# Down products of the last two jobs with the tokens as stationary operand

### What does this kernel compute?

```python
x = x + 0.5 * ffn(layernorm(x))      # first expert layer
x = x + attention(layernorm(x))      # 16 heads of 8, learned relative positions, reach 99
x = x + 0.5 * ffn(layernorm(x))      # second expert layer

def ffn(xt):                         # D 128, E 8 experts, hidden 352, the shared one 192
    scores = softmax(xt @ gate_w.T)
    topk_w, topk_i = top_k(scores, 2)
    comb = zeros((T, E)).at[arange(T)[:, None], topk_i].add(topk_w)
    for e in range(E):
        y = y + comb[:, e:e+1] * ((silu(xt @ w1[e]) * (xt @ w3[e])) @ w2[e])
    return y + (silu(xt @ sw1) * (xt @ sw3)) @ sw2
```

### What does the change do?

In jobs 1 and 2 a down product is done per tile of 128 tokens, with the hidden rows of that tile as stationary operand and w2 (128 columns) as moving one, so that the sum is token by channel. Job 1's sum starts from x, put into bank 4 by a product with the identity, and is not drained, transposed or added: the norms of the own tiles and xb (now on VectorE, ahead of the projections) read bank 4. In job 2 the second tile's sum goes to bank 7; each is added to x straight from its bank, and the second tile's store is issued by ScalarE. The six warm transposes among job 1's last down products go, and all eight late relative products stand behind them. Small products of job 2 rotate over two banks and not three.

```diff
@@ -199,7 +199,7 @@
                       ("low", n + 3)]
-            steps += {0: [("v", 1), ("warm", 8, COOL_BANK)], 1: [("fill", 1)], 2: [("xb",)]}.get(g, [])
+            steps += {0: [("v", 1), ("warm", 8, COOL_BANK)], 1: [("fill", 1)]}.get(g, [])
         for half in range(2):
@@ -242,19 +242,16 @@
     put(*[(end + 7 + m // 2, ("piece", m)) for m in range(PAIRS)])
-    for i in range(2 * NU, 2 * NU + DOWN_LAG):
-        rounds[i].append(("warm", 1, DOT_BANK, 2 * NU - 3))
     steps += sum(rounds, [])
-    steps += [("drain", 1)] + [("piece", m) for m in range(PAIRS, PAIRS + 2)] + [("back", 1)]
-    steps += [("piece", m) for m in range(PAIRS + 2, 2 * PAIRS)]
+    steps += [("piece", m) for m in range(PAIRS, 2 * PAIRS)]
     for n, t in ((3, 0), (4, 1)):
-        steps += [("add", 1, t), ("stat", n, t), ("variance", n), ("rsqrt", n)]
-    steps += [("scale", 3), ("scale", 4), ("proj", "halo"), ("v", 0), ("warm", 3, DOT_BANK), ("turned", 1), ("pick", "halo", 0),
+        steps += [("stat", n, t), ("variance", n), ("rsqrt", n)]
+    steps += [("scale", 3), ("scale", 4), ("proj", "halo"), ("v", 0), ("xb",), ("warm", 3, DOT_BANK), ("turned", 1), ("pick", "halo", 0),
               ("proj", "k"), ("proj", "q"), ("pick", "halo", 1), ("warm", 3, DOT_BANK)]
...
     steps += head_steps()
-    return steps + sum(ffn_rounds(2), []) + [("drain", 2), ("back", 2)] + [("add", 2, t) for t in JOBS[2]]
+    return steps + sum(ffn_rounds(2), []) + [("add", 2, t) for t in JOBS[2]]
@@ -271,10 +268,13 @@
+LAST_Y_BANK = 7
 ALONE = sum(step in MISC for step in STEPS[:STEPS.index(("up", 1, 2))])
-MISC_AT = [MISC_BANK + (MISC_BANKS - 1 if i < ALONE else (i - ALONE) % MISC_BANKS) for i in range(len(MISC))]
+LATE = MISC.index(("flip", 6))
+MISC_AT = [MISC_BANK + (MISC_BANKS - 1 if i < ALONE else (i - ALONE) % MISC_BANKS if i < LATE else (i - LATE) % 2) for i in range(len(MISC))]
@@ -302,6 +302,11 @@
+def y_at(j, i):
+    return (LAST_Y_BANK, 0) if j == NJOBS - 1 and i else (Y_BANK, i * D)
@@ -417,6 +422,7 @@
         s_turned_lines, s_lines = sem("s_turned_lines"), sem("s_lines")
+        s_first = sem("s_first_tile")
         s_lines_out = [sem(f"s_lines_out{j}") for j in range(NJOBS)]
@@ -470,6 +476,15 @@
+        def tile_out(eng, t):
+            eng.wait_ge(s_add, len(ADDS) - len(OWN) + t + 1)
+            eng.dma_start(out_d[t * P:(t + 1) * P, :], x[:, t, :]).then_inc(s_out, 16)
+        def normed(n, t):
+            return bank[:, Y_BANK, t * D:(t + 1) * D] if n in (3, 4) else x[:, t, :]
@@ -606,9 +621,7 @@
                 shares_in(sp, 2, group)
-            for t in OWN:
-                sp.wait_ge(s_add, len(ADDS) - len(OWN) + t + 1)
-                sp.dma_start(out_d[t * P:(t + 1) * P, :], x[:, t, :]).then_inc(s_out, 16)
+            tile_out(sp, 0)
             sp.wait_ge(s_out, 16 * len(OWN))
@@ -677,10 +690,6 @@
                     fill(*i)
-                if kind == "xb":
-                    pool.wait_ge(s_wide, 16)
-                    pool.wait_ge(s_add, len(JOBS[0]) + len(JOBS[1]))
-                    nc.gpsimd.tensor_tensor(xb[:], x[:, 0:QT, :], bp.unsqueeze(1).broadcast_to([P, QT, D]), ALU.add).then_inc(s_xb, 1)
                 if kind == "low" and i[0] % 2:
@@ -690,11 +699,13 @@
                     dve.wait_ge(s_x[n], 16)
-                if n in (2, 3, 4):
-                    dve.wait_ge(s_add, ADDS.index(("add", min(n - 2, 1), t)) + 1)
+                if n == 2:
+                    dve.wait_ge(s_add, ADDS.index(("add", 0, t)) + 1)
+                if n in (3, 4):
+                    dve.wait_ge(s_y, unit_number(2, 0))
                 if n >= 5:
                     dve.wait_ge(s_x2, t + 1)
-                nc.vector.bn_stats(stats[:, n, i, :], x[:, t, :]).then_inc(s_stats, 1)
+                nc.vector.bn_stats(stats[:, n, i, :], normed(n, t)).then_inc(s_stats, 1)
@@ -711,8 +722,15 @@
                 for i, t in enumerate(NORMS[n]):
-                    nc.vector.tensor_scalar(xn[:, n % 2, i, :], x[:, t, :], mv[:, n, i, 0:1], rstd[:, n, i:i + 1],
+                    nc.vector.tensor_scalar(xn[:, n % 2, i, :], normed(n, t), mv[:, n, i, 0:1], rstd[:, n, i:i + 1],
                                             ALU.subtract, ALU.mult).then_inc(s_xn, 1)
+            def xb_of():
+                dve.wait_ge(s_wide, 16)
+                dve.wait_ge(s_y, unit_number(2, 0))
+                nc.vector.tensor_tensor(xb[:], bank[:, Y_BANK, 0:QT * D].rearrange("p (t d) -> p t d", t=QT),
+                                        bp.unsqueeze(1).broadcast_to([P, QT, D]), ALU.add).then_inc(s_xb, 1)
@@ -790,9 +808,16 @@
                 i = JOBS[j].index(t)
-                dve.wait_ge(s_back, j + 1)
-                nc.vector.tensor_tensor(x[0:m, t, :], bank[0:m, misc_bank("back", j), i * D:(i + 1) * D], x[0:m, t, :],
-                                        ALU.add).then_inc(s_add, 1)
+                if j == 0:
+                    dve.wait_ge(s_back, 1)
+                    b, c = misc_bank("back", 0), i * D
+                else:
+                    b, c = y_at(j, i)
+                    if j == NJOBS - 1 and i == 0:
+                        dve.wait_ge(s_first, 1)
+                    else:
+                        dve.wait_ge(s_y, unit_number(j + 1, 0))
+                nc.vector.tensor_tensor(x[0:m, t, :], bank[0:m, b, c:c + D], x[0:m, t, :], ALU.add).then_inc(s_add, 1)
@@ -893,7 +918,7 @@
             steps = {"low_part": low_weights, "stat": stat, "variance": variance, "scale": scale, "flip_low": flip, "gating": gating,
-                     "hidden": hidden, "add": add, "proj": proj, "pick": pick, "piece": piece, "relr": relr_steps, "v": values, "score": score, "low": low, "onorm": onorm, "inverse": inverse, "share": share, "oadd": oproj}
+                     "hidden": hidden, "add": add, "proj": proj, "pick": pick, "piece": piece, "relr": relr_steps, "v": values, "xb": xb_of, "score": score, "low": low, "onorm": onorm, "inverse": inverse, "share": share, "oadd": oproj}
             for kind, *i in STEPS:
@@ -1049,6 +1074,7 @@
                     steps[kind](*i)
+            tile_out(act, 1)
@@ -1145,9 +1171,14 @@
                     pe.wait_ge(s_w2[part_starts.index(u)], 16)
+                if j == 1 and u == 0:
+                    pe.wait_ge(s_yT, 1)
+                    pe.wait_ge(s_x[1], 16)
+                    mm(bank[:, Y_BANK, 0:w], ident[:], x[:, 0:HALO_TILE, :], start=True, stop=False)
+                if j == 2 and u == 0:
+                    pe.wait_ge(s_xb, 1)
                 if j and u == 0:
-                    pe.wait_ge(s_yT, j)
                     pe.wait_ge(s_xnT, FLIPS[j])
@@ -1155,8 +1186,16 @@
                     hidden = gc[0:m, (weighed(n) - 1) % GC_RING, 0:w]
-                mm(bank[:, Y_BANK, 0:w], w2[0:m, u, :], hidden, start=(u == 0),
-                   stop=(u == NU - 1)).then_inc(s_y, 1)
+                if j == 0:
+                    mm(bank[:, Y_BANK, 0:w], w2[0:m, u, :], hidden, start=(u == 0), stop=(u == NU - 1)).then_inc(s_y, 1)
+                else:
+                    for i in range(len(JOBS[j])):
+                        b, c = y_at(j, i)
+                        ins = mm(bank[:, b, c:c + D], hidden[:, i * P:(i + 1) * P], w2[0:m, u, :], start=(u == 0 and j == NJOBS - 1),
+                                 stop=(u == NU - 1 and (j == NJOBS - 1 or i > 0)))
+                        if j == NJOBS - 1 and u == NU - 1 and i == 0:
+                            ins.then_inc(s_first, 1)
+                    ins.then_inc(s_y, 1)
@@ -1241,7 +1280,7 @@
                 if n == 0:
-                    pe.wait_ge(s_yT, 2)
+                    pe.wait_ge(s_xb, 1)
                 if n == 1:
```

### What does the profiler show before the change?

One profiled execution on the slowest core, in us unless ns is written; L12 is line 12 of the kernel. 1 busy time (PEld: TensorE's weight loads), 2 busy tenths in 40 slices (PEclk: granted clock), 3 DMA queues, 4 the chain that ended last, 5 costly groups with the idle time before them and its releaser, 6 DMA issues.

```text
span 158.5 us, 3289 instructions; the slowest of 8 cores (157.4 to 158.5 us)
## 1 busy us (share of the span) xinstructions
PE 149.8 (95%) x1064; PEld 125.3 (79%) x1064; DVE 90.3 (57%) x283; ACT 86.8 (55%) x220; POOL 84.1 (53%) x114
## 2 busy tenths in 40 slices
PE   7989999999999998999999999999999899999991
PEld 7778788888878887899985686567777799999960
DVE  0639765766998359345332579888844393334321
ACT  3285575586553753576434638646794455443510
POOL 4653599899646957417670205644320107568550
PEclk9999999999999999999999999999999999999999
DMA  3899996530000059918899999930000000400001
GB/s 85 212 301 291 318 351 216 98 90 4 2 0 0 5 170 284 207 43 270 152 254 318 326 179 201 309 147 4 0 2 4 0 0 8 132 0 0 4 0 33
DMA packets 14756, 19.90 MB, mean 126 GB/s; under 512 B 860, under 2 KB 11924, under 8 KB 14612
## 3 DMA queue, kind: packets, MB, share of 16 engines
q1 hardware_dynamic: 14740, 19.69, 45.1%
HBM read 14.16 MB, written 5.53 MB: 124 GB/s over the span
## 4 chain that ended last, share of the span: by engine, by line
PE 81%; DVE 7%; ACT 5%; issue 2%; DMA 2%; POOL 1%; DVEq 0%; POOLq 0%; ACTq 0%
PE bank L1158 22%; PE bank L1116 12%; PE bank L1120 11%; PE bank L1117 11%; PE bank L1251 7%; PE bank L1275 5%; DVE xn L714 2%; DMA x<-x_in 2%; PE bank L1135 2%; PE bank L1238 2%; ACT band L1013 2%; PE bank L1192 2%; PE bank L1217 1%; PE bank L1193 1%; POOL rstd L636 1%
## 5 line engine op out<-in xcount | busy, mean ns | idle before, releaser
L649 POOL TENSOR_TENSOR g<-g,weight 128x256 f32<-128x256 f32 (+1 forms) x66 | 53.8, 832 | 30.0 <-DVE g L788 10.9
L1116 PE MATMUL bank<-xhi,w_hi 128*128 128x256 f32 (+1 forms) x144 | 54.6, 379 | 1.4 <-ACT xhi L911 1.0
L932 ACT ACTIVATE th<-bank 128x256 f32<-128x256 f32 (+1 forms) x72 | 29.7, 412 | 37.8 <-PE bank L1120 36.4
L788 DVE TENSOR_TENSOR g<-th,bank 128x256 f32<-128x256 f32 (+1 forms) x66 | 29.5, 453 | 33.9 <-ACT th L932 31.9
L1158 PE MATMUL bank<-g,w 128*128 128x256 f32 (+1 forms) x144 | 46.2, 411 | 0.0
L1120 PE MATMUL bank<-xlo,w_hi 128*128 128x256 f32 (+1 forms) x144 | 42.7, 296 | 0.0
L1117 PE MATMUL bank<-xhi,w_lo 128*128 128x256 f32 (+1 forms) x144 | 42.6, 296 | 0.0
L1116 PEld LDWEIGHTS bank<-xhi,w_hi 128*128 128x128 f32 x144 | 26.8, 186 | 6.6 <-issue 1.6
L1117 PEld LDWEIGHTS bank<-xhi,w_lo 128*128 128x128 f32 x144 | 26.9, 187 | 3.2 <-issue 0.2
L1120 PEld LDWEIGHTS bank<-xlo,w_hi 128*128 128x128 f32 x144 | 26.8, 186 | 0.3 <-DVE xlo L720 0.3
L1158 PEld LDWEIGHTS bank<-g,w 128*128 128x128 f32 x144 | 22.7, 189 | 1.7 <-issue 0.6
(11 more groups left out here) (120 smaller groups left out, 203.6 us busy)
## 6 DMA issues: line engine op xcount, KB each, us to landing
band<-rel_rows SPq DMA_DIRECT2D x8, 656.0 KB, 9.5
rel_rows<-band SPq DMA_DIRECT2D x8, 400.0 KB, 4.7
rel_rows<-band SPq DMA_DIRECT2D x2, 1024.0 KB, 10.8
band<-w_in SPq DMA_DIRECT2D x4, 384.0 KB, 7.7
sc<-pick_in SPq DMA_DIRECT2D x1, 1024.0 KB, 14.6
weight<-shares SPq DMA_DIRECT2D x2, 512.0 KB, 5.3
w<-w_in SPq DMA_DIRECT2D x2, 384.0 KB, 10.1
weight<-shares SPq DMA_DIRECT2D x1, 712.0 KB, 6.6
```

The lines of the kernel that those rows point to most:

```text
L649: nc.gpsimd.tensor_tensor(gc[0:m, at, 0:w], g[0:m, n % G_RING, 0:w], weight[0:m, UNITS[u][0][0], 0:w], ALU.mult).then_inc(s_gc, 1)
L788: nc.vector.tensor_tensor(to, th[0:m, n % TH_RING, 0:w], h3, ALU.mult).then_inc(s_g, 1)
L932: nc.scalar.activation(th[0:m, n % TH_RING, 0:w], bank[0:m, b1, c1:c1 + w], ACT.Silu).then_inc(s_th, 1)
L1116: mm(out, hi_w[:, cols], hi_x, start=True, stop=False)
```

### What were the times without the change?

| | before |
|---|---|
| median of 3 runs | 160.46 us |
| the profiled execution's own time | 160.49 us |
| its span, slowest core (all 8: 157.4 to 158.5) | 158.5 us |
| TensorE busy | 149.8 us, 95% |
| TensorE weight loads busy (they overlap its products) | 125.3 us, 79% |
| VectorE, ScalarE, GpSimd busy | 90.3, 86.8, 84.1 us |
| granted TensorE clock, by core | 0.994 to 1.0 |
| chain that ended last: TensorE / VectorE / ScalarE | 81% / 7% / 5% |
| of it the down products, line 1158 | 22% |

### What was expected?

TensorE was taken to set the time in jobs 1 and 2; +0.5 (rounds) +0.4 (x product) -1.1 (end) -0.6 (middle) = -0.8 us, less a little for the narrower rotation, gave 159.8 us, between 159.0 and 160.7 us.

### What happened to the run time?

The kernel now needs 0.69% less time.

The changed kernel takes 159.23 us (median of 6 runs, 159.15 to 159.32) against 160.38 us for the kernel before beside it: ratio 0.9931 (95% interval 0.9917 to 0.9944), 1.1 us or 0.7% faster. The 160.38 us is the median of 6 runs, one of which took 178.21 us in a slow state of the chip and is left out of the ratio.

A forecast was written before the change was run, and what follows sets the result against it.

The forecast's parts named there:

- the end of the kernel: After job 2's last product: an add of about 0.29 us follows directly, so the second store goes out 1.1 us earlier.
- TensorE sets the time in jobs 1 and 2: Jobs 1 and 2: TensorE is busy 95% of the span, so any column or record added to a down product is paid.
- A down product of four records of 128 columns costs hardly more than two of 256: Down products of jobs 1 and 2: 0.45 us against 0.44, about 0.01 more per unit, 0.5 us over 48.
- The way to a slower kernel: Rounds with fp32r products: two extra loads per unit do not hide, 5.5 us over 48, 164.5 us; chance of slower 0.14.
- The product that puts x into bank 4 costs 0.44 us: Job 1's start, bound by TensorE: the added product that puts x into bank 4 adds 0.44 us.
- The middle, between job 1 and the attention, gains 0.6 us: Last down product some 0.45 us earlier without six warm transposes; of a norm chain over 1 us shorter, 0.6 us counted.
- ScalarE's copies would stay ahead: Middle: eight band copies, 3.25 us, still stand ahead of the key copy and move only with the last down product.
- The narrower rotation of small products costs a little: Small products of job 2: the slots lost to the narrower rotation take a little off the 0.8 us gain.

### Why was the prediction right, and where a step of it was not?

The forecast was 159.8 us, between 159.0 and 160.7; measured were 159.23 us.

The main cause of the measured 1.1 us is the end of the kernel. The output used to wait for a copy by ScalarE (the drain), two transposes and then the adds; with the sum already token by channel the adds follow the last product. From the last weighings of job 2 to the adds it takes 2.63 us in place of 3.79. With job 2's down products, drain, transposes and adds alone put back in their old form those 3.79 us were back and the kernel took 160.05 us in place of 159.23. The prediction said 1.1 us for this; it was 1.16. The other terms, gains and costs, nearly cancel.

- *TensorE sets the time in jobs 1 and 2, where the down products are 22% of the chain of waits.* Right in the main, though the 22% covers all three jobs: in the changed kernel, where they have lines of their own, job 0 has 9% and jobs 1 and 2 have 13%.
- *A down product of four records of 128 columns costs hardly more than two of 256.* Right. It was read from four such products of the attention's values at 0.113 us each, and in the rounds they take 0.113 us as well. A round grew from 1.14 to 1.15 us. The two stages with the rounds, which hold about 37 of the 48 down products, pay 0.17 and 0.15 us for it; forecast were 0.5 us for all 48 together. The way to a slower kernel, two more loads per unit that don't hide at 0.14 us a record (0.12 us a unit, which over 48 is 5.8 us and not the 5.5 written), did not come about. In the Trainium skill, TensorE: Matmul & The Clock Gate, Back-to-back issue gap, the spacing in a stream of load and product pairs is said to be set by both of them, pipelined. This trace agrees with the pipelining, as the loads take 0.19 us each and still follow one another at 0.113 us; which of the two sets that distance it does not show.
- *The product that puts x into bank 4 costs 0.44 us.* Right: 0.43 us between its start and the next record's.
- *The middle, between job 1 and the attention, gains 0.6 us: 0.45 from the six warm transposes and the rest from the shorter norm chain.* This is the step that failed in part. The middle gained 0.51 us, and all of it is the warms: taken out of the kernel before by themselves they gave 0.54 us in that stretch and 0.5 us in time. The norm chain gave nothing, though its last result comes 5.31 us behind the weighings in place of 7.35. TensorE takes its work in the order of the program's list. Ahead of the q and k projections stands the pick of the halo (the neighbouring tokens), which also waits for the halo's projection behind ScalarE's eight band copies (3.25 us), and in the kernel before this path and the norms ended within 0.03 us of each other. With job 1 left in its old form (drain, transposes and adds kept, warms gone, job 2 new) the stretch took 11.67 us, the changed kernel 11.70. That ScalarE's copies would stay ahead was foreseen; that they hide the norm chain entirely was not.
- *The narrower rotation of small products costs a little.* It costs nothing that can be seen: with job 2 back in its old form and the rotation still over two banks, the stretch from the attention's first product to job 2's last weighings took 57.70 us, before 57.71.
- *Left out of the sum:* from the last add to the end of the span it is 0.45 us shorter. Of that, 0.17 us comes back as time outside the span (1.95 us before, 2.12 after). Of the 0.28 us that are left, about 0.2 go with the second store's own queue: with both stores given back to SyncE, last stage and time outside the span together took 4.38 us in place of 4.20. The kernel's time can't confirm it (159.27 against 159.23 us), and the other 0.1 us is not explained.

That the total came out inside the range is so only in part by merit. The gain of 0.8 us that was added up had 0.2 us too much cost in the rounds, 0.1 us too much gain in the middle, and nothing for the last stretch.

What the sum shows once it is split by job: job 1's half of the change, the warms apart, costs 0.43 + 0.17 = 0.60 us and earns nothing between its first down product and the attention; job 2's half costs 0.15 and earns 1.16. The kernel with only the warms gone and job 2 changed took 158.47 us, 0.7 us less than the whole change (0.9889 of before, 0.9874 to 0.9904, against 0.9931, 0.9917 to 0.9944).

### What carries over to other kernels?

A layout that spares the copy and the transpose behind a sum is worth what stands between the last product and the last store; ask for each place where it is used what releases the next stage, as here the same rewrite earned 1.16 us at the end and nothing in the middle, where another engine's queue held the next products. Fillers among products that might wait on another engine are not free: where the wait is shorter than the filler, they push the last product back by the difference. Here six of 0.11 us cost 0.54 us. Before a chain of small steps is shortened, compare its end with the ends of the other work that the next step waits for. The chain of waits names only the path that ended last: the norms were not in it in the kernel before and were in it with the warms gone and job 1 old, and both times the other path ended within 0.04 us of them, so that shortening the norms could gain nothing.

### What was not expected of the hardware?

- Swapping operands of a plain fp32 product of 256 tokens, so that every 128 columns need a load of their own, cost about 0.01 us per product of 0.44 us (0.32 us in two stages with some 37 of them). Loads of fresh data, written shortly before by GpSimd, kept to 0.113 us, where the warm transposes with their loads of the identity took 0.11.
- Two stores of 64 KB each, issued from two queues, changed the time by no more than its scatter: 159.23 against 159.27 us with one. The Trainium skill, DMA: Bandwidth & Descriptors, Issuing engines are not separate DMA queues, says that a second issuing engine saves only the time on the sequencer. This case agrees: the two issues take 0.81 us on one queue, each takes 0.34 to 0.37 us on its own, and the stage behind the last add differs by 0.14 us.
- A span that ends earlier is not all gained time: here 0.17 us of a last stage that was 0.45 us shorter came back between the end of the span and the end of the kernel's time.
